# First two blocks of a feature-interaction kernel: split column writes, a second issuing queue, low parts on VectorE, and a later slot for block 1's layer 1

## The edit

Apart from the semaphores of `rot`, only the code of the first steps differs. For block 0 the fields' half of `columns` is transposed as soon as the gather has landed, before the fifth products are made; their half is transposed and written later. ScalarE's queue issues the second copies of the fields' rows of blocks 0 and 1 and the read of `base` for block 0, beside SyncE's queue. Each part of `rot` has a semaphore of its own. Block 1 is transposed into the storage of `halves`, so it does not wait for block 0's writes. The low parts of layer 1's products of blocks 0 and 1 are made by VectorE instead of GpSimd, and the low part of the layer-2 weights (`w2_low`) is made in step -3 instead of at the start. The gathers that step -2 would issue are put into step -1. Block 1's layer-1 matmuls move from the end of step -1 to slots 4 to 7 of step 0; the copies of `base`, the `cur` activations and `pair_hi` get other slots in steps -1 and 0. The matmuls, activations and low parts stay the same in number and shape; one transpose of block 0 becomes two halves, and block 1 writes both halves as before.

```diff
...
 POOL_AT = {"sum": 0, "cur_low_1": 3, "pair_low_2": (7, 10), "cur_sum_1": 14, "gather": (2, 6, 10, 13)}
+FIRST_PAIRS = (4, 5, 6, 7, 7)
+FIRST_BASE = {(-1, 3): 1, (0, 8): 2}
+FIRST_ACT = {"cur_1": 9, "cur_high_1": 9, "pair_high_2": (11, 13)}
+FIRST_CUR_LOW = {-1: 1, 0: 6}
 TURNED = 3 * F
...
         columns_made, turned_out, x_rows_ready = sem("columns_made"), sem("turned_out"), sem("x_rows_ready")
-        base_in, rot_in, last_in, base_ready = sem("base_in"), [sem("rot_even_in"), sem("rot_odd_in")], [sem("last_even_in"), sem("last_odd_in")], sem("base_ready")
+        fifth_turned, fifth_out = sem("fifth_turned"), sem("fifth_out")
+        base_in, rot_in, last_in, base_ready = sem("base_in"), [[sem(f"rot{a}_{p}_in") for a in range(4)] for p in ("even", "odd")], [sem("last_even_in"), sem("last_odd_in")], sem("base_ready")
         paired = sem("paired")
...
+        second_columns = halves[:, 0, :, :]
+        def columns_of(k):
+            return second_columns if k == 1 else columns[:]
+        def rows_from(slot, first, step, copies, count):
+            return bass.AP(turned.tensor, slot * TURNED * COLS + first,
+                           [[COLS, F], [step, copies], [1, count]])
         def has(i, inner, ahead):
...
-            def rows_from(slot, first, step, copies, count):
-
-                return bass.AP(turned.tensor, slot * TURNED * COLS + first,
-                               [[COLS, F], [step, copies], [1, count]])
-
             def write_columns(k):
...
                     quadrant = slice(F * n, F * n + F)
-                    sp.dma_start(rows_from(k % 4, P * n, 2 * F * COLS, 2, P), columns[quadrant, :, :]
+                    sp.dma_start(rows_from(k % 4, P * n, 2 * F * COLS, 2, P), columns_of(k)[quadrant, :, :]
                                  ).then_inc(turned_out, 16)
+                    if k == 1:
+                        continue
                     sp.dma_start(rows_from(k % 4, F * COLS + P * n, 0, 1, P), columns[quadrant, 0, :]
...
                 wait_count(sp, paired, 4 * (k - 1))
+                read_rot(k)
+                wait_count(sp, pair_used, 3 * (k - 1))
+                read_last(k)
+                wait_count(sp, base_ready, k)
+                sp.dma_start(base[:], rows_from(k % 4, 0, 0, 4, COLS)).then_inc(base_in, 16)
+            def read_rot(k):
                 for a in range(4):
-                    sp.dma_start(rot[:, k % 2, a, :], rows_from(k % 4, 4 * a * COLS, COLS, 4, COLS)).then_inc(rot_in[k % 2], 16)
-                wait_count(sp, pair_used, 3 * (k - 1))
+                    sp.dma_start(rot[:, k % 2, a, :], rows_from(k % 4, 4 * a * COLS, COLS, 4, COLS)
+                                 ).then_inc(rot_in[k % 2][a], 16)
+            def read_last(k):
                 for n in range(2):
...
                                  rows_from(k % 4, 2 * F * COLS, 0, 1, COLS)).then_inc(last_in[k % 2], 16)
-                wait_count(sp, base_ready, k)
-                sp.dma_start(base[:], rows_from(k % 4, 0, 0, 4, COLS)).then_inc(base_in, 16)
-
-            for k in range(BLOCKS):
+            def first_block():
+                sp.wait_ge(columns_made, 1)
+                for n in range(4):
+                    quadrant = slice(F * n, F * n + F)
+                    sp.dma_start(rows_from(0, P * n, 0, 1, P), columns[quadrant, 0, :]).then_inc(turned_out, 16)
+                sp.wait_ge(turned_out, 128)
+                read_rot(0)
+                sp.wait_ge(fifth_turned, 1)
+                for n in range(4):
+                    quadrant = slice(F * n, F * n + F)
+                    sp.dma_start(rows_from(0, 2 * F * COLS + P * n, 0, 1, P), columns[quadrant, 1, :]
+                                 ).then_inc(fifth_out, 16)
+                write_columns(1)
+                sp.wait_ge(fifth_out, 64)
+                read_last(0)
+                read_columns(1)
+            first_block()
+            for k in range(2, BLOCKS):
                 write_columns(k)
...
-                if has(i, inner, 2):
+                if has(i, inner, 2) and not (isinstance(i, int) and i < 0):
                     pool.wait_ge(pair_hi_ready, 2 * (i + 2) + g + 1)
...
                             pair_low(i, inner, g)
-                    if q == POOL_AT["cur_low_1"] and has(i, inner, 1):
+                    if q == (POOL_AT["cur_low_1"] if inner else FIRST_CUR_LOW.get(i, POOL_AT["cur_low_1"])) and has(i, inner, 1):
                         pool.wait_ge(cur_hi_ready, i + 2)
...
                         if POOL_AT["gather"][n] == q and fetch:
+                            if not inner and i == -2:
+                                continue
+                            if not inner and i == -1:
+                                gather(4 * group - 4 + n, parity)
                             gather(4 * group + n, parity)
...
                                    ACT.Copy).then_inc(pair_hi_ready, 1)
+            def copy_base(k):
+                act.wait_ge(base_in, 16 * (k + 1))
+                wait_count(act, paired, 4 * k)
+                act.activation(bank[:, BASE, :], base[:], ACT.Copy).then_inc(base_ready, 1)
+            def write_copies(k):
+                act.wait_ge(columns_made, k + 1)
+                for n in range(4):
+                    act.dma_start(rows_from(k, F * COLS + P * n, 0, 1, P),
+                                  columns_of(k)[F * n:F * n + F, 0, :]).then_inc(turned_out, 16)
...
                 d0 = DQ * (k4 % PER_TILE)
+                at = {**ACT_AT, **FIRST_ACT} if not inner and i == 0 else ACT_AT
                 for q in range(QUARTERS):
                     scale_group(i, r, inner, q)
-                    if q == ACT_AT["base_3"] and has(i, inner, 3):
-                        act.wait_ge(base_in, 16 * (i + 4))
-                        wait_count(act, paired, 4 * (i + 3))
-                        act.activation(bank[:, BASE, :], base[:], ACT.Copy).then_inc(base_ready, 1)
+                    if not inner and i == -4 and q == 0:
+                        write_copies(0)
+                    if not inner and i == -4 and q == 13:
+                        act.wait_ge(turned_out, 128)
+                        act.dma_start(base[:], rows_from(0, 0, 0, 4, COLS)).then_inc(base_in, 16)
+                    if not inner and i == -3 and q == 0:
+                        write_copies(1)
+                    if q == ACT_AT["base_3"] and has(i, inner, 3) and not (not inner and i in (-2, -1)):
+                        copy_base(i + 3)
+                    if not inner and (i, q) in FIRST_BASE:
+                        copy_base(FIRST_BASE[i, q])
                     if q == ACT_AT["fifth_high_4"] and has(i, inner, 4) and k4 % PER_TILE == 0:
...
                                        ACT.Copy).then_inc(x_rows_ready, 1)
-                    if q == ACT_AT["cur_1"] and has(i, inner, 1):
+                    if q == at["cur_1"] and has(i, inner, 1):
                         act.wait_ge(pair_used, 3 * (i + 1) + 3)
...
                                        ACT.Relu).then_inc(cur_ready, 1)
-                    if q == ACT_AT["cur_high_1"] and has(i, inner, 1):
+                    if q == at["cur_high_1"] and has(i, inner, 1):
                         act.activation(cur_h[:, (r + 1) % 4].rearrange("p d (q b) -> p q d b", q=4), by_column,
                                        ACT.Relu).then_inc(cur_hi_ready, 1)
-                    if q == ACT_AT["pair_high_2"][0]:
+                    if q == at["pair_high_2"][0]:
                         pair_high(i, inner, 0)
-                    if q == ACT_AT["pair_high_2"][1]:
+                    if q == at["pair_high_2"][1]:
                         pair_high(i, inner, 1)
...
                               ALU.subtract).then_inc(w1_ready, 1)
-            for n in range(2):
-                dve.wait_ge(w2_hi, n + 1)
-                dve.tensor_tensor(w2_l[:, 16 * n:16 * n + 16, :], w2_raw[:, 16 * n:16 * n + 16, :],
-                                  w2_h[:, 16 * n:16 * n + 16, :].bitcast(F32), ALU.subtract).then_inc(w2_lo, 1)
+            def w2_low():
+                for n in range(2):
+                    dve.wait_ge(w2_hi, n + 1)
+                    dve.tensor_tensor(w2_l[:, 16 * n:16 * n + 16, :], w2_raw[:, 16 * n:16 * n + 16, :],
+                                      w2_h[:, 16 * n:16 * n + 16, :].bitcast(F32), ALU.subtract).then_inc(w2_lo, 1)
+            def first_pair_low(k, g):
+                dve.wait_ge(pair_hi_ready, 2 * k + g + 1)
+                dve.tensor_tensor(pair_lo[:, 2 * g:2 * g + 2, :], pair_z[:, 2 * g:2 * g + 2, :],
+                                  pair_hi[:, 2 * g:2 * g + 2, :].bitcast(F32), ALU.subtract).then_inc(pair_lo_ready[g], 1)
+            def first_turn(h, signal):
+                dve.transpose(columns[:, h, :].rearrange("p (d b) -> p d b", d=DQ),
+                              rows[:, 0, F * h:F * h + F, 0:DQ].rearrange("p f d -> p d f")).then_inc(signal, 1)
...
```

(25 more changed lines are left out.)

## The computation

```python
e = jnp.stack([tbl_0[ids[:, 0]], ..., tbl_31[ids[:, 31]]], axis=1)   # (1024, 32, 32)
x0, prev, outs = e, e, []
for W in (filter_0, filter_1):            # (1, 32*32, 128) and (1, 32*128, 128)
    z = jnp.einsum('bhd,bmd->bhmd', x0, prev)
    b, h, m, d = z.shape
    cur = jax.nn.relu(jnp.einsum('bpd,pn->bnd', z.reshape(b, h * m, d), W[0]))
    prev = cur
    outs.append(cur)
z = jnp.sum(jnp.concatenate(outs, axis=1), axis=-1)        # (1024, 256)
h = jnp.concatenate([z, dense_ctx], axis=1)
h = jnp.maximum(h @ W_top1 + b_top1, 0.0)
h = jnp.maximum(h @ W_top2 + b_top2, 0.0)
y = h @ W_top3
```

## Baseline

| what | value |
|---|---|
| median of three runs | 1754.38 us (1754.09 to 1754.78) |
| profiled execution | 1753.9 us, span 1751.9 us |
| TensorE matmul busy | 1655.1 us (94%) |
| VectorE busy | 1528.0 us (87%) |
| ScalarE busy | 1372.7 us (78%) |
| GpSimd busy | 1332.9 us (76%) |
| TensorE busy from 60 to 80 us, from 80 to 100 us | 5.56 us, 16.21 us |
| TensorE busy from 200 to 400 us | 198.78 us |

### Profiler output for the unedited kernel

The page is one execution under the profiler, slowest core; times in us unless marked ns, Lnnn a source line. Parts: engine busy times, 40 slices in busy tenths (PEclk is TensorE's granted clock), DMA queues, the critical chain, the costliest instruction groups (busy, mean ns, idle before and its releaser), DMA issues.

```text
span 1751.9 us, 32809 instructions
## 1 busy us (share of the span) xinstructions
PE 1655.1 (94%) x7080; PEld 1317.0 (75%) x7080; DVE 1528.0 (87%) x4742; ACT 1372.7 (78%) x4502; POOL 1332.9 (76%) x1036
## 2 busy tenths in 40 slices
PE   0299999999999999999999999999999999999999
PEld 0268788787887788878877888878888778888873
DVE  1249999999999999999989999999999999899884
ACT  1298888888888888888878888888888888888850
POOL 7678888888888888888878888878887876666530
PEclk9999999999999999999999999999999999999999
DMA  3567666666676677666756766766677666767430
GB/s 105 146 136 162 155 137 156 157 158 132 154 161 153 136 159 162 147 142 159 162 117 158 162 131 157 161 154 137 155 161 161 132 152 153 158 134 158 87 74 0
DMA packets 131702, 248.76 MB, mean 142 GB/s; under 512 B 24130, under 2 KB 53058, under 8 KB 131427
## 3 DMA queue, kind: packets, MB, share of 16 engines
q0 software_dynamic: 45056, 138.44, 43.2%
q1 hardware_dynamic: 86498, 109.02, 19.8%
HBM read 100.57 MB, written 12.59 MB: 65 GB/s over the span
## 4 chain that ended last, share of the span: by engine, by line
PE 85%; DVE 5%; issue 3%; ACT 2%; POOL 2%; DMA 1%; SPq 0%; DVEq 0%; ACTq 0%
PE bank L590 28%; PE bank L592 27%; PE bank L591 27%; DVE chain L482 4%; POOL rows L235 2%; ACT work L348 2%; PE bank L610 1%; PE bank L662 1%; DVE pair_z L432 1%; ACT pair_hi L327 0%; PE bank L654 0%; PE bank L652 0%; PE bank L653 0%; POOL pair_lo L247 0%; DMA base<-turned 0%
## 5 line engine op out<-in xcount | busy, mean ns | idle before, releaser
L348 ACT ACTIVATE work<-bank,x_rows 128x128 f32<-128x128 f32 x4096 | 1159.6, 385 | 245.3 <-PE bank L592 235.2
L482 DVE SCALAR_TENSOR_TENSOR chain<-bank,x_rows,chain 128x128 f32<-128x128 f32 x3072 | 848.3, 340 | 61.2 <-PE bank L592 56.7
L590 PE MATMUL bank<-w_h,cur_h 128*128 128x512 f32 x2048 | 811.9, 396 | 17.5 <-ACT work L348 15.4
L592 PE MATMUL bank<-w_l,cur_h 128*128 128x512 f32 x2048 | 798.0, 390 | 0.0
L591 PE MATMUL bank<-w_h,cur_l 128*128 128x512 f32 x2048 | 798.0, 390 | 0.0
L590 PEld LDWEIGHTS bank<-w_h,cur_h 128*128 128x128 f32 x2048 | 384.3, 188 | 139.0 <-ACT work L348 57.2
L592 PEld LDWEIGHTS bank<-w_l,cur_h 128*128 128x128 f32 x2048 | 384.4, 188 | 81.8
L591 PEld LDWEIGHTS bank<-w_h,cur_l 128*128 128x128 f32 x2048 | 384.7, 188 | 75.3
L261 POOL TENSOR_TENSOR scaled_sum<-work 128x512 f32<-128x512 f32 x256 | 341.8, 1335 | 81.4 <-ACT work L348 70.7
L247 POOL TENSOR_TENSOR pair_lo<-pair_z,pair_hi 128x1024 fp32r<-128x1024 f32 x128 | 330.4, 2582 | 66.5 <-ACT pair_hi L327 39.1
L482 DVE SCALAR_TENSOR_TENSOR chain<-bank,x_rows,scaled_sum 128x128 f32<-128x128 f32 x1024 | 285.4, 339 | 69.7 <-PE bank L592 66.1
(11 more groups left out here) (54 smaller groups left out, 580.7 us busy)
## 6 DMA issues: line engine op xcount, KB each, us to landing
work<-work POOLq DMA_DIRECT2D x256, 512.0 KB, 5.0
rot<-turned SPq DMA_DIRECT2D x256, 256.0 KB
base<-turned SPq DMA_DIRECT2D x64, 256.0 KB, 4.4
turned<-columns SPq DMA_DIRECT2D x256, 32.0 KB
last_hl<-turned SPq DMA_DIRECT2D x128, 64.0 KB, 4.2
rows<-tbl,ids_now POOLq DMA_INDIRECT x256, 4.1
turned<-columns SPq DMA_DIRECT2D x256, 16.0 KB
work<-w SPq DMA_DIRECT2D x1, 2048.0 KB, 10.1
```

The lines of the kernel that those rows point to most:

```text
L348: mul = act.activation(scaled[:, d, g, N * j:N * j + N], bank[:, U_SCALED + g % 2, N * j:N * j + N], ACT.Copy, scale=x_rows[:, r % 8, f, d ...
L482: dve.scalar_tensor_tensor(chain[:, d, j, :], bank[:, U_CHAINED[g], N * j:N * j + N], x_rows[:, slot % 8, GROUP * (GROUPS + g) + j, d:d + ...
L590: pe.matmul(acc, wh, hi, start=start, stop=False)
L592: return pe.matmul(acc, wh, lo, start=False, stop=stop)
```

## On the chip

Change in run time: -0.26%.

The changed kernel takes 1750.37 us (1749.38 to 1751.09 over 11 runs); the kernel before takes 1754.78 us (1753.75 to 1755.99 over 11 runs). The ratio is 0.9974 with a 95% interval of 0.9965 to 0.9983. The forecast was 1739.6 us, from 1734 to 1746 us: the direction was right and the size was missed by a factor of more than three. The profiled execution spans 1748.0 us, against 1751.9 us before.

What follows compares the result with a forecast made beforehand. TensorE was taken to set the pace from about 100 us, so only the run-up could gain. Scaling starts 16.5 us earlier, some is given back in step 0, leaving 105.0 - 90.2 = 14.8 us: 1739.6 us, from 1734 to 1746.

Steps and rivals of the forecast that it cites:

- The earlier start of the run-up: Before block 0's scaling: about 2.1 us back from the gathers, scaling from about 69.5 us, 16.5 us earlier.
- The second half would be ready near 90 us: Block 2 in step 0: splits in slots 11 and 13, GpSimd's low parts following, second half ready near 90 us.
- The time of the same matmul before: Kernel before, step 0: matmuls matching block 2's second half stand near 105 us; 105.0 - 90.2 = 14.8 us.
- Each microsecond should come off the end: Whole kernel: each microsecond by which TensorE reaches its steady pace earlier should come off the end.
- The strongest way to the other side: GpSimd, waiting for ScalarE's later slots, holds back block 0's folds and sums; step 1 stalls, about 1760 us; slower 0.02.

## Looking back

### Why the prediction was wrong in size

The forecast was 14.8 us faster; 4.4 us were measured (1754.78 to 1750.37 us).

**The main cause.** Step 0 is the stretch in which TensorE and ScalarE work through block 0's 16 groups (TensorE multiplies a group, ScalarE scales it) while block 2's layer 1 is prepared for TensorE's products behind them. In the changed kernel this preparation stands too late in ScalarE's order, and its two halves run in lock step. The first high half is made at 86.44 us and GpSimd's low half of it is ready only at 90.05 us, so TensorE idles for 3.53 us in front of block 2's first product. ScalarE makes the second high half behind scaling group 13, and group 13's matmuls stand on TensorE behind that first product. So the two halves are made one after the other through three engines: ScalarE idles for 4.27 us, TensorE again for 2.13 us, and the third product of block 2 starts at 97.79 us.

Two edits show what this cost. With the second high half made one slot earlier, ahead of scaling group 13, the second idle stretch is gone and the kernel takes 1746.34 us, which saves 7.9 us against the kernel before instead of 4.4. With block 2's `base` and both high halves made earlier still, and the low part of block 1 behind the first low half, neither idle stretch is left and it takes 1742.26 us, which saves 12.9 us. So of the 10.4 us by which the forecast was missed, undoing the lock step gives back 3.5, and moving the whole preparation forward, so that the first half is in time too, another 5.0 (no run tells the shares of its four moves apart). No limit of the traffic or of the later steps stood against these 8.5 us. GpSimd's slow low halves are a part of the two waits: with VectorE making them, the stretch from the first high half to the third product shrank by 1.9 us and both waits stayed, at 2.1 us each.

The Trainium skill, "TensorE: Matmul & The Clock Gate", part 2, section "Step-by-step: what each phase is for", says that the engine pulls only weight loads ahead and keeps matmuls in program order. The trace agrees: group 13 could have run once the scaling of group 11 ended at 86.7 us, and it ran at 91.61 us, behind the product that waited.

**The earlier start of the run-up: right.** I forecast 2.1 us from the gathers once the weight subtraction no longer ran beside them; the two slow ones fell from 2.17 and 1.89 to 0.95 us and the fields were there at 44.97 instead of 47.22 us. I forecast the start of block 0's scaling near 69.5 us; it was 69.82 us, against 85.99 before.

**"The second half would be ready near 90 us": wrong, and the step that failed.** The forecast let ScalarE walk through slots 11 to 13 of step 0 (places in its order, of 16) at its own pace and GpSimd follow, and let the matching product start at 90.2 us as soon as the half was ready. It had looked at which engine each half waits for, but not at what stands ahead of it in the same engine's order: scaling group 13 does not run freely, it needs TensorE, and TensorE was waiting for the first half. The first low half was ready at 90.05 us, the second at 97.6, and the third product came at 97.79 us, 7.6 us behind the 90.2 of the sum. The lock step is 1.9 us of these 7.6 (2.6 if the 0.7 us by which that run came later to block 2's first product is taken off): with the second high half moved forward the third product still started only at 95.91 us, because 12 matmuls stood between the first product and the third and ran at half clock. With all of block 2's preparation moved forward it started at 91.76 us.

**The time of the same matmul before: slightly wrong.** The forecast set it near 105.0 us; in the kernel before, the third product of block 2 started at 104.18 us. So 0.8 us of the forecast gain did not exist.

**TensorE's clock: missed.** After the idle stretch of 3.53 us the matmuls followed each other at 0.43 us instead of 0.23, that is at 1.2 instead of 2.4 GHz, and the mean granted clock from 90 to 97.8 us was 0.63. After the second one (2.13 us) the first matmuls came at 0.23 us, but from 99.27 to 102.25 us they came at 0.43 again. From the third product to the first matmul of step 1 it took 3.18 us instead of 2.27, and until the clock was back near 102.5 us another 0.8 us were lost. Before, the clock was 1.00 from 86 to 107 us, where TensorE's waits were at most 1.02 us. The terms add up: 14.8 - 7.6 - 0.8 - 0.9 - 0.8 = 4.7 us, and GpSimd's sums of scaled groups run 4.6 to 4.7 us ahead of the kernel before in blocks 1 to 21.

**"Each microsecond should come off the end": true to 0.8 us in the total, but by chance.** The lead of 4.7 us holds until 600 us and is 3.9 us in the last block, as are the spans. In between it is not kept: four blocks of the middle take 1.0 to 1.3 us longer than before (4.6 us together) and one takes 3.8 us less. The forecast had neither, and they nearly cancel.

**The strongest way to the other side, that step 1 stalls and all is lost: partly what happened, in another place.** The forecast's way to lose all was GpSimd holding back block 0's folds and sums behind ScalarE's later slots. GpSimd's first sum of scaled groups came at 98.85 us, 4.4 us ahead of before; TensorE and ScalarE waited for each other instead, one step earlier. Keeping the new data path with the old order of step 0 took 1745.07 us and saved 9.2 us instead of 4.4, so the new order of step 0 as a whole cost 4.8 us. Within it, block 1's layer 1 among block 0's groups is worth 3.9 us (with it alone put back at the end of step -1 the kernel took 1753.78 us and saved 0.5), and the late slots cost 8.7 us (1753.78 against 1745.07 us, both with layer 1 in its old place).

### What to carry to other kernels

When work is moved to a later slot of a software pipeline, follow it in the order of every engine that it passes through: a preparation that stands behind an instruction which itself waits for the consumer of the other preparation turns two parallel preparations into a chain. Here ScalarE's second high half stood behind a scaling that needed TensorE, and TensorE stood waiting for the first half. Place such work ahead of the first instruction that needs the waiting engine; one slot was worth 3.5 us. A run-up gain is read at the first instruction of the steady pace (here TensorE's first matmul of step 1), not at the first instruction that starts earlier.

### What the runs showed of the hardware that was not expected

**Gathers beside a VectorE subtraction.** GpSimd's gathers of 0.95 us took 2.17 and 1.89 us beside VectorE's subtraction of two buffers in SBUF (4.49 us), and 2.78 and 1.90 us where the subtraction was moved to (4.45 us); in the freed place both are 0.95 us. The Trainium skill, "SBUF — State Buffer", section "Who interferes with whom", says that a VectorE instruction with two SBUF inputs contends with a GpSimd instruction that reads SBUF, and infers that such an instruction does not hold up the making of descriptors. Both bear on a gather, which reads its indices (`ids_now`) and is issued as a DMA by GpSimd. These rows show the gathers held up, so for them the first statement fits and the inference does not carry over; no run tells which part of a gather was held.

**The middle of the kernel is not neutral.** Apart from the semaphores of `rot`, all kernels run the same loops in the middle, yet some blocks take different times. Blocks count from 0 here, and a block's time is that from GpSimd's first sum of scaled groups in it to the first one in the next. Block 21 takes 24.93 us in the kernel before and 24.96 us with the low halves on VectorE, but 26.18 to 26.21 us in the five others; block 37 repeats this. Block 31 takes 29.65 us before, where VectorE stood still for 3.59 us within a group with no releaser in the profile, and 25.74 to 26.00 us in all the others; blocks 27 and 43 are about 1.05 us shorter before. Blocks 21 and 37 explain 2.5 of the 2.9 us by which the run with the low halves on VectorE gains on the full change behind step 0, and all five blocks explain why the full change's lead goes from 4.7 to 3.9 us. In block 21, VectorE and GpSimd of the changed kernel:

```profile
637.27 1.28 POOL L334 TENSOR_TENSOR cur_l<-cur,cur_h 128x512 fp32r<-128x512 f32 x1 [2.11 <-ACT cur_h L445]
637.48 1.63 DVE L578 TENSOR_TENSOR halves<-chain 128x512 f32<-128x512 f32 x1
```

and of the kernel before:

```profile
641.79 0.68 DVE L494 TENSOR_TENSOR halves<-chain 128x512 f32<-128x512 f32 x1
641.94 1.69 POOL L294 TENSOR_TENSOR cur_l<-cur,cur_h 128x512 fp32r<-128x512 f32 x1 [2.11 <-ACT cur_h L380]
```

The engine that starts first takes its usual time (1.28 or 0.68 us) and the other takes longer. In the changed kernel it is VectorE, whose chain TensorE depends on, that is held. The same page and section of the Trainium skill says that the order of issue decides which of the two engines is blocked; the trace agrees here. In the kernel before VectorE starts 0.15 us ahead of GpSimd, and 0.14 us ahead with the low halves on VectorE; in the changed kernel GpSimd starts 0.21 us ahead. VectorE's operation is 0.95 us longer then. That this order makes the whole 1.25 us of the block is an inference from the rows, which no run isolated, and what stopped VectorE in block 31 stays open.
